# Second expert layer of a decoder block: the down product in three fp32r passes instead of one fp32 product

## What was changed

The down product becomes three fp32r passes like the other two. Its weights are therefore split into a high and a low half in the set-up (`Dh`, `Dl` in place of `Dn`), and the gated product `t_s` is split for each chunk: ScalarE writes the high half `th`, GpSimd subtracts it from `t_s` and writes the low half `tl`. The gated product before the coefficients is written back into its up bank in PSUM instead of the SBUF buffer `rc_s`. LAG2 goes from 3 to 4, the `t_s` buffers from 5 to 3, with 4 buffers of each half, and the copy-out of bank 6 moves from slot 3 to slot 4. `three` is the function that the gate and up products use.

```diff
@@ -70,14 +70,14 @@
 
 LAG1, NB1, RB1, WB, XB, BB = 4, 6, 4, 3, 3, 6
 
-LAG2, RB2, CB2, TB2 = 3, 4, 3, 5
+LAG2, RB2, TB2, HB2 = 4, 4, 3, 4
 SC = 4
 BG = 2
 NBG = NP2 // BG
 
 
 SLOTS = dict(cmbA=-5, cmbB=-4, paggr=-3, prstd=-2, pnb=-1, pxn=0, pxT_ps=2, pxT=2, fxl=3, lg=4, sc=5, rt_a=6, rt_b=7,
-             rt_c=8, rt_d=9, c_ps=12, cT=12, accS=3, tp=6, x2=10)
+             rt_c=8, rt_d=9, c_ps=12, cT=12, accS=4, tp=6, x2=10)
 
 
 def steps_at(i, p):
@@ -232,14 +232,14 @@
             a = allocator(st)
             Gh, Gl = (a(n, [P, NC2, P], F32R) for n in ("Gh", "Gl"))
             Uh, Ul = (a(n, [P, NC2, P], F32R) for n in ("Uh", "Ul"))
-            Dn = a("Dn", [P, NC2, P])
+            Dh, Dl = (a(n, [P, NC2, P], F32R) for n in ("Dh", "Dl"))
             yg = a("yg", [P, 2, TPS, 2, D])
             fxh, fxl = (a(n, [P, 2 * ST], F32R) for n in ("fxh", "fxl"))
             cT = a("cT", [E2, ST])
             cw = a("cw", [P, TPS, E2])
             r_s = a("r_s", [P, RB2, ST])
-            rc_s = a("rc_s", [P, CB2, ST])
             t_s = a("t_s", [P, TB2, ST])
+            th, tl = (a(n, [P, HB2, ST], F32R) for n in ("th", "tl"))
             accS = a("accS", [P, ST])
             st6p = a("st6p", [P, TPS, 6])
             mvp = a("mvp", [P, TPS, 2])
@@ -290,7 +290,7 @@
         B = {n: sem("f1_" + n) for n in (
             "xT_ps xh xl up r hh hl dn yT yt_ps ysb w1h w1l w2h w2l").split()}
         F = {n: sem("f2_" + n) for n in (
-            "up gate act rc t dn accS tp x2 cmb1 cmb bst pstat prstd pnb pxn pxT_ps fxh xT fxl lg sc cw c_ps cT "
+            "up gate act rc t th tl dn accS tp x2 cmb1 cmb bst pstat prstd pnb pxn pxT_ps fxh xT fxl lg sc cw c_ps cT "
             "chain").split()}
         s_cs = sem("c_rows_out")
         s_bc = [sem(f"c_broadcast{g}") for g in range(4)]
@@ -302,11 +302,11 @@
         def f2_dst(g):
 
             if g < NG - 1:
-                hi, lo = ((Gh, Gl), (Uh, Ul), (Dn, None))[g // 4]
+                hi, lo = ((Gh, Gl), (Uh, Ul), (Dh, Dl))[g // 4]
                 c = g % 4 * 4
-                return [(hi[:, c:c + 4, :], lo[:, c:c + 4, :] if lo is not None else None, slice(0, 4))]
-            return [(hi[:, NP2:NC2, :], lo[:, NP2:NC2, :] if lo is not None else None, slice(n, n + 1))
-                    for n, (hi, lo) in enumerate(((Gh, Gl), (Uh, Ul), (Dn, None)))]
+                return [(hi[:, c:c + 4, :], lo[:, c:c + 4, :], slice(0, 4))]
+            return [(hi[:, NP2:NC2, :], lo[:, NP2:NC2, :], slice(n, n + 1))
+                    for n, (hi, lo) in enumerate(((Gh, Gl), (Uh, Ul), (Dh, Dl)))]
 
         def f2_bank(g):
             return bank[FB2[g % 4]][:, :].rearrange("p (a b) -> p a b", a=4)
@@ -582,11 +582,17 @@
             for t in range(TPS):
                 gather(1, t)
             rstd(1)
+            def low_t(n):
+                pool.wait_ge(F["th"], n + 1)
+                pool.tensor_tensor(tl[:, n % HB2, :], t_s[:, n % TB2, :], th[:, n % HB2, :].bitcast(F32), ALU.subtract)\
+                    .then_inc(F["tl"], 1)
+
             for i in range(NS):
                 for p in range(NC2):
                     for name, j in steps_at(i, p):
                         if name == "prstd":
                             rstd(j)
+                    low_t(i * NC2 + p)
                     if i + 2 < NS and p % 2 == 0 and p < 8:
                         gather(i + 2, p // 2)
 
@@ -797,7 +803,13 @@
                     act.wait_ge(F["tp"], j)
                 copy(accS[:, :], bank[6][:, :]).then_inc(F["accS"], 1)
 
-            for g in (*range(8), NG - 1):
+            def high_t(n):
+                act.wait_ge(F["t"], n + 1)
+                if n >= HB2:
+                    act.wait_ge(F["dn"], n - HB2 + 1)
+                copy(th[:, n % HB2, :], t_s[:, n % TB2, :]).then_inc(F["th"], 1)
+
+            for g in range(NG):
                 act.wait_ge(s_f2ps, g + 1)
                 for hi, lo, part in f2_dst(g):
                     ins = copy(hi, f2_bank(g)[:, part, :])
@@ -825,6 +837,9 @@
                     if n >= RB2:
                         act.wait_ge(F["t"], n - RB2 + 1)
                     act.activation(r_s[:, n % RB2, :], bank[n % 3][:, :], ACT.Silu).then_inc(F["act"], 1)
+                    if n >= 1:
+                        high_t(n - 1)
+            high_t(NS * NC2 - 1)
             acc_out(NS - 1)
 
 
@@ -1030,14 +1045,9 @@
 
             for g in range(NG):
                 dve.wait_ge(s_f2ps, g + 1)
-                if g // 4 == 2:
-                    for hi, lo, part in f2_dst(g):
-                        ins = dve.tensor_copy(hi, f2_bank(g)[:, part, :])
-                else:
-                    dve.wait_ge(s_f2h, g + 1 if g < 8 else 9)
-                    for hi, lo, part in f2_dst(g):
-                        if lo is not None:
-                            ins = tt(lo, f2_bank(g)[:, part, :], hi.bitcast(F32), ALU.subtract)
+                dve.wait_ge(s_f2h, g + 1)
+                for hi, lo, part in f2_dst(g):
+                    ins = tt(lo, f2_bank(g)[:, part, :], hi.bitcast(F32), ALU.subtract)
                 ins.then_inc(s_f2l, 1)
 
             pc = Chain(dve, F["chain"])
@@ -1149,7 +1159,7 @@
                     dve.wait_ge(F["act"], n + 1)
                     dve.wait_ge(F["up"], n + 1)
                     if n >= TB2:
-                        dve.wait_ge(F["dn"], n - TB2 + 1)
+                        dve.wait_ge(F["tl"], n - TB2 + 1)
                     r, up = r_s[:, n % RB2, :], bank[3 + n % 3][:, :]
                     if p == 0:
                         tt(t_s[:, n % TB2, :], r, up, ALU.mult).then_inc(F["t"], 1)
@@ -1158,9 +1168,9 @@
                         if (p - 1) % BG == 0:
                             g = (p - 1) // BG
                             dve.wait_ge(s_bc[g % 4], 32 * (i * NBG // 4 + g // 4 + 1))
-                        tt(rc_s[:, m % CB2, :], r, up, ALU.mult).then_inc(F["rc"], 1)
+                        tt(up, r, up, ALU.mult).then_inc(F["rc"], 1)
                         dve.wait_ge(F["rc"], m + 1)
-                        tt(t_s[:, n % TB2, :], rc_s[:, m % CB2, :], bcb[:, p - 1, :], ALU.mult).then_inc(F["t"], 1)
+                        tt(t_s[:, n % TB2, :], up, bcb[:, p - 1, :], ALU.mult).then_inc(F["t"], 1)
             residual(NS - 1)
 
 
@@ -1430,11 +1440,12 @@
 
             def down_product(n):
                 j, p = n // NC2, n % NC2
-                pe.wait_ge(F["t"], n + 1)
+                pe.wait_ge(F["tl"], n + 1)
                 if p == 0 and j >= 1:
                     pe.wait_ge(F["accS"], j)
-                mm(bank[6][:, :], Dn[:, weights_of(p), :], t_s[:, n % TB2, :], start=(p == 0), stop=(p == NC2 - 1))\
-                    .then_inc(F["dn"], 1)
+                w = weights_of(p)
+                three(bank[6][:, :], Dh[:, w, :], Dl[:, w, :], th[:, n % HB2, :], tl[:, n % HB2, :], start=(p == 0),
+                      stop=(p == NC2 - 1)).then_inc(F["dn"], 1)
 
             def to_tokens(j):
                 pe.wait_ge(F["accS"], j + 1)
```

## The computation

```python
def _L0_ffn_ref(hidden_states, gate_w, gate_bias, w_gate, w_up, w_down, sh_gate, sh_up, sh_down):
    # 4096 tokens of H = 128; E = 32 routed experts of I = 64, top 8; one shared pair of experts (I * 2 = 128)
    ...
    combine = (jax.nn.one_hot(tki, E, dtype=tkw.dtype) * tkw[..., None]).sum(1)
    g = jax.nn.silu(jnp.einsum('th,eih->tei', h, w_gate))
    u = jnp.einsum('th,eih->tei', h, w_up)
    routed = jnp.einsum('tei,ehi->th', g * u * combine[:, :, None], w_down)
    sg = jax.nn.silu(h @ sh_gate.T)
    shared = sg * (h @ sh_up.T) @ sh_down.T
    return (routed + shared).reshape(B, S, Hd)
x = x + _L0_ffn_ref(_layernorm(x, axis=-1), ...)
```

## Where the time went without the edit

| | |
|---|---|
| Median of 3 runs | 787.2 us (786.48 to 791.47) |
| The profiled execution's own time | 787.2 us |
| Its span | 785.5 us |
| TensorE busy | 690.9 us (88%) |
| VectorE busy | 543.8 us (69%) |
| ScalarE busy | 353.4 us (45%) |
| GpSimd busy | 347.5 us (44%) |
| Mean granted TensorE clock | 0.932 |

### One profiled run, no edit

The page is one execution under the profiler, slowest core; times in us unless marked ns, Lnnn a source line. Parts: engine busy times, 40 slices in busy tenths (PEclk is TensorE's granted clock), DMA queues, the critical chain, the costliest instruction groups (busy, mean ns, idle before and its releaser), DMA issues.

```text
span 785.5 us, 10921 instructions
## 1 busy us (share of the span) xinstructions
PE 690.9 (88%) x3478; PEld 496.2 (63%) x3478; DVE 543.8 (69%) x1285; ACT 353.4 (45%) x627; POOL 347.5 (44%) x406
## 2 busy tenths in 40 slices
PE   6966699999980899999997279999999999999997
PEld 5853366666760677777776256666666666666664
DVE  1335666666740799999996459687878777777664
ACT  1254466665420466666666153534344444344231
POOL 4200237777886799999995540404040404000000
PEclk9865799999995899999999569999999999999999
DMA  8800300000112246666521174909092919181720
GB/s 247 333 1 0 81 1 28 28 28 28 35 35 79 89 138 183 197 201 182 174 86 58 37 160 107 223 23 235 18 208 51 214 35 210 42 202 30 182 64 14
DMA packets 73557, 84.17 MB, mean 107 GB/s; under 512 B 15600, under 2 KB 42169, under 8 KB 73500
## 3 DMA queue, kind: packets, MB, share of 16 engines
q1 hardware_dynamic: 68016, 74.92, 36.3%
q0 software_dynamic: 4096, 8.40, 3.8%
q10 hardware_dynamic: 1388, 0.15, 0.1%
HBM read 64.51 MB, written 18.87 MB: 106 GB/s over the span
## 4 chain that ended last, share of the span: by engine, by line
PE 59%; POOL 20%; DVE 7%; issue 7%; ACT 5%; DMA 1%; ACTq 1%; POOLq 0%; SPq 0%; DVEq 0%
PE bank L1436 15%; POOL h1h L556 7%; PE bank L1233 7%; PE bank L1235 6%; PE bank L1234 6%; POOL W2l L541 4%; PE bank L1173 4%; POOL W2h L536 3%; PE score_banks L1235 3%; PE score_banks L1233 3%; PE score_banks L1234 3%; ACT sm L701 2%; PE bank L1316 2%; POOL x_sorted L514 2%; PE bank L1272 2%
## 5 line engine op out<-in xcount | busy, mean ns | idle before, releaser
L827 ACT ACTIVATE r_s<-bank 128x512 f32<-128x512 f32 x136 | 81.2, 598 | 163.4 <-PE bank L1235 161.8
L1436 PE MATMUL bank<-t_s,Dn 128*128 128x512 f32 x272 | 138.4, 592 | 0.0
L1027 DVE TENSOR_TENSOR h1l<-r,h1h 128x512 fp32r<-128x512 f32 x92 | 113.4, 1251 | 16.2 <-POOL h1h L556 16.2
L1233 PE MATMUL bank<-fxh,Gh 128*128 128x512 f32 x136 | 99.5, 732 | 0.0
L1163 DVE TENSOR_TENSOR t_s<-rc_s,bcb 128x512 f32<-128x512 f32 x128 | 88.6, 692 | 4.4
L1161 DVE TENSOR_TENSOR rc_s<-r_s,score_banks 128x512 f32<-128x512 f32 x85 | 58.0, 682 | 40.9 <-PE score_banks L1235 21.6
L556 POOL TENSOR_SCALAR h1h<-r 128x512 fp32r<-128x512 f32 x92 | 73.8, 806 | 19.6 <-ACT r L765 17.3
L575 POOL TENSOR_TENSOR mvp<-mvp,meps 128x4 f32<-128x4 f32 x8 | 1.6, 197 | 179.5 <-DVE mvp L1065 179.5
L567 POOL DMA_INDIRECT yg<-y_sorted,posi x64 | 64.5, 1007 | 24.9 <-issue 18.4
L496 POOL TENSOR_TENSOR sm<-sm,rden 128x512 f32<-128x512 f32 x32 | 33.3, 1042 | 91.1 <-DVE rden L1001 90.7
L514 POOL DMA_INDIRECT x_sorted<-xsb,posi x64 | 63.8, 996 | 16.2 <-issue 16.0
(11 more groups left out here) (282 smaller groups left out, 1650.9 us busy)
## 6 DMA issues: line engine op xcount, KB each, us to landing
bcb<-c_rows SPq DMA_DIRECT2D x128, 256.0 KB, 7.3
wraw<-in_L_xattn_W SPq DMA_DIRECT2D x46, 256.0 KB, 2.8
x_sorted<-wraw SPq DMA_DIRECT2D x1, 5888.0 KB, 18.9
xg<-x_sorted SPq DMA_DIRECT2D x23, 256.0 KB, 3.4
y_sorted<-ysb SPq DMA_DIRECT2D x23, 256.0 KB, 3.0
ctxb<-in_ctx SPq DMA_DIRECT2D x8, 256.0 KB, 5.0
out<-x_all SPq DMA_DIRECT2D x8, 256.0 KB, 2.3
x_sorted<-xsb,posi POOLq DMA_INDIRECT x64, 2.3
```

Source lines behind the costliest of these rows:

```text
L827: act.activation(r_s[:, n % RB2, :], bank[n % 3][:, :], ACT.Silu).then_inc(F["act"], 1)
L1027: tt(h1l[:, n % NB1, :], r1[:, n % RB1, :], h1h[:, n % NB1, :].bitcast(F32), ALU.subtract)\
L1233: mm(dst, wh, xh, start=start, stop=False)
L1436: mm(bank[6][:, :], Dn[:, weights_of(p), :], t_s[:, n % TB2, :], start=(p == 0), stop=(p == NC2 - 1))\
```

## Forecast, written ahead of the run

The prediction took TensorE to set the pace in the second expert layer: 787.2 us, less 27 for shorter down products, plus 5 for stalls, set-up and tail, gave 765 us, range 758.5 to 777.

## Timing with the edit

Slower: a run takes 5.8% more time than it did.

The changed kernel takes 834.67 us (median of 12 runs, 831.46 to 837.08), the kernel before 789.3 us in the same runs: a ratio of 1.058 (95% interval 1.055 to 1.061). It is 5.8% slower; the forecast was 765 us. The span of the profiled execution is 835.2 us (785.5 before).

What follows compares the result with a forecast made beforehand.

Steps and rivals of the forecast that it cites:

- TensorE's term: Second expert layer: three fp32r passes for the fp32 down product save 0.2 us on each of 136 chunks, 27 us.
- The step that failed: VectorE beside GpSimd in the second layer: gated product with one PSUM operand stays at 0.69 us; VectorE 30 of 35 us.
- The sign: First layer, quoted rows: GpSimd's subtraction took 1.705 us beside VectorE's 1.25 us operations.
- My way to a slower result: Six tiles with gathers: two-SBUF-operand contention, GpSimd's subtraction near 1.8 us, 42 us a tile, 805 us; slower by over 1%: 0.05.
- my sum: GpSimd per tile, second layer: 17 x 1.1 us plus eight gathers at 1.3 with gaps plus 1.2, about 31 of 35 us.
- GpSimd's lateness: Second layer: gathers push low halves back by up to 4 us; down products four chunks behind leave about 5.
- The allowance for stalls: Whole program: 4 us of stalls in all, with 1 us more for longer set-up and tail.
- the sum without any allowance: Whole kernel: 787.2 us less the 27 us from the shorter down products, before stalls, set-up and tail are added.

## Afterwards

### Why the prediction was wrong

The forecast was 765 us; the kernel took 834.7, against 789.3 before.

**The main cause is GpSimd's new subtraction, which, while it runs, holds up VectorE's operations that read two SBUF inputs, and a scalar operation between SBUF buffers.** Taken out of the changed kernel, it brought the time from 834.7 to 784.9 us. Shortened from 1.29 to 0.33 us, with every wait kept, it left 787.9 us. Run in full length on data that nobody reads, with nothing waiting for what it writes, it cost nearly everything again: 831.6 us. With it running beside them, VectorE's combination took 665 ns for 347, and three operations on 4 or 32 columns took 1.2 us for 0.16 to 0.19, two of them seen in the timeline to end with the subtraction beside them; with the short subtraction the negated mean took 0.29 us. That made 41.6 us more of VectorE's busy time in the program, 38.6 us a tile for 31.9, where TensorE's own work would make about 36.9 us. VectorE, which had been hidden behind TensorE, became the engine that TensorE waits for: in the tile that was read, four stalls, 5.5 us, for its products and its residual, and a fifth one, of 2.1 us, for the normalisation behind its negated mean, with the granted clock at 0.71 in the 4 us around it. The Trainium skill, in "SBUF — State Buffer", section "Who interferes with whom", states a rule for the port pair that the two engines share: VectorE contends with GpSimd where it has two SBUF inputs and GpSimd reads SBUF, or where it runs in a 2-port mode, and whoever issues first has the pair for the whole instruction while the other blocks. The traces agree with it, with the negated mean at 604.48 + 1.25 us beside the subtraction at 604.44 + 1.27 us as one of the pairs. VectorE's products with an input in PSUM stayed at 0.69 us, and its searches for the largest values and their marking, from SBUF to SBUF, kept their 0.15 to 0.18 us in the midst of subtractions, so that the theory of my experiments, which had every operation with both sides in SBUF held up, was too wide. Its statistics and its reciprocal kept their times as well, but never ran beside a subtraction in the layer, and show nothing.

**TensorE's term was right, though its working was not.** I took a chunk from 2.25 to about 2.05 us, as three fp32r passes take 0.69 us and the fp32 product 0.88; free of stalls, a chunk takes 2.04 to 2.06 us. But the 0.88 us do not follow from the times that I gave for it: from 603.17 to the weight load at 604.04, less 0.23, is 0.64 us. They follow from the start of the second pass itself, 604.27 - 603.17 - 0.23 = 0.87 us, in the kernel before:

```profile
604.27 0.40 PE L1234 MATMUL bank<-fxl,Gh 128*128 128x512 f32 x1
```

**The step that failed: contention was asked only of the big product.** I saw that VectorE's operations with one operand in PSUM keep their speed beside GpSimd, saw that the rewritten gated product has this form, and priced VectorE as unchanged at 30 us a tile of 35. For the big product that held, at 0.69 us. (The kernel before had 31.9 us a tile already, and a tile of 17 shorter chunks with its transposes comes to about 36.9 us, so the room was as small as I took it.) Left out were VectorE's many small operations between SBUF buffers. I read their cost in the kernel before, where GpSimd hardly ran beside them; once GpSimd works through 17 subtractions of 1.29 us a tile, each of them can meet one. VectorE's time went to 38.6 us a tile. The sign was in a row that I quoted: in the first layer's part of the kernel before, VectorE's subtraction of 512 columns with both inputs in SBUF has a mean of 1251 ns beside a busy GpSimd, but its single durations run from 692 to 1785 ns. I took the 1.25 us as its own time, where by the spread it was being held up. My way to a slower result named two SBUF operands as well, but put the loss into GpSimd's subtraction growing to 1.7 us and GpSimd pacing the layer. It took 1.29 us (1.1 in my sum) and was not what TensorE waited for; it was VectorE that was lengthened.

**A smaller step: an engine's order.** VectorE waits in its own order for a reciprocal root that GpSimd makes behind its subtractions, 2.0 us a tile. With the negated mean and the normalisation one slot later this wait fell to 0.7 us a tile and the kernel took 829.7 us, 5 us less, hardly clear of the noise. TensorE's wait for the normalisation did not shrink (12.9 us for 12.1), so the order is a small part of the loss at most, and what made the gain is open. I had looked at GpSimd's lateness only for the low halves, which in the end delayed TensorE hardly at all (0.7 us in the layer).

**The allowance for stalls was mis-sized too.** I gave 4 us for the whole program. Even without the subtraction the kernel took 784.9 us, where the sum without any allowance gives 760. The shorter chunk leaves VectorE less room: its residual is late, TensorE stands 1.9 us for it in each of six tiles, and the granted clock then drops to 0.50 for some 3 us, so that the next chunk took 3.5 us for 2.04. With the residual three slots earlier the kernel without the subtraction took 776.6 us at full clock in these stretches, and short waits for VectorE at three places of a tile were left. So of 27 us that the passes could give, 10.3 us against the kernel before were reached in the best run here. How the rest divides between VectorE's load and ScalarE's added copy, which now stands between two Silus, is open; no run here removed the copy.

### What to carry to other kernels

Before work goes to a GpSimd that was mostly idle, list every operation of VectorE in that stretch by where its operands lie, the small ones above all: one on four columns costs as much as GpSimd's instruction still has to run. A cheap test is to run the moved instruction on dummy data that nobody waits for; it prices the contention alone. And when the pacing engine is made 10% faster, ask how much room the second one has at its worst slots, not on the average of a tile.

### What the runs showed of the hardware

A subtraction of 512 columns on GpSimd took 1.29 us, and one of 64 columns 0.33 us, so (1.292 - 0.329) / 448 = 2.15 ns a column and 0.19 us besides. The 1.04 us on which I had based 1.1 came from a product one of whose operands is repeated along the row. The Trainium skill, in "GPSIMD Engine Reference", section "Elementwise — side-by-side cycle accounting", puts such an operation at about 2.6 cycles an element; at its 1.2 GHz that makes an estimate of 2.2 ns, and the slope measured here agrees.

VectorE writing its product back into the PSUM bank that it reads cost 690 ns for 682 with the result in SBUF, so this part of the change was as good as free.

In the changed kernel the longer stall was not the one behind which TensorE's clock fell. After the 2.96 us before 588.45 the granted clock was 1.00 (586 to 594 us), after the 2.12 us before 607.47 it was 0.71 (606 to 610 us), and the same two stalls of the tile before, 2.95 and 2.16 us, were followed by passes 0.23 and 0.42 us apart. The length of the last stall alone does not tell what it does to the clock.
